# Two mixture-of-experts levels: chosen shares broadcast by DMA, constant part in the bias product, weights loaded a stage earlier

## What was changed

The shares are split in three column groups of one tile: all shares, the shares of the chosen experts (at column 8), and the shares of the others (from column 32). The tile is turned once. The chosen shares go to DRAM and come back by DMA, one row to 128 partitions, for each turn; they replace share and mask, since `share * relu(x W1 + b1)` is wanted of chosen experts only. Of the others the constant `relu(b1) @ W2` is added to b2 in one group of products at the level's start (`b2_rest`), and the bias product of each column block takes `b2_rest` and the whole turned tile. Relu reads the first layer's bank directly, the first layer has two sets of banks, the weights of level 0 load in `ln2` and those of level 1 in level 0, and level 1 adds its result to x and stores it by column block.

```diff
--- before.py
+++ after.py
@@ -1320,6 +1320,7 @@
         k_table = dram("k_table", (NP, C))
         v_table = dram("v_table", (NP, C))
         r_table = dram("r_table", (NP, 256))
+        chosen_0, chosen_1 = dram("chosen_0", (4, NP)), dram("chosen_1", (8, NP))
         table = dram("edge_table", (ST * P, FIELDS))
         s_table = dram("s_table", (ST * P, H))
         p_table = dram("p_table", (ST * P, H))
@@ -1380,12 +1381,7 @@
                       edge[:, :, :].rearrange("p t f -> p (t f)"), pos_i[:, :].bitcast(F32), scale, h_scale)
         att.close()
         g.end_phase()
-        layer_1(g, d, x, xn, lo_t, dst_t, tile_node, r_table)
-        with g.semaphore("result_out") as done, nc.Block() as block:
-            @block.sync
-            def _(sp):
-                sp.dma_start(out, x[:, :, :].rearrange("p k n -> p (k n)")).then_inc(done, 16)
-                sp.wait_ge(done, 16)
+        layer_1(g, d, x, xn, lo_t, dst_t, tile_node, r_table, chosen_0, chosen_1, out)
 
 
 W = 256
@@ -1964,7 +1960,7 @@
 SLOTS = 8
 
 
-def layer_1(g, d, x, xn, lo_t, dst_t, tile_node, r_table):
+def layer_1(g, d, x, xn, lo_t, dst_t, tile_node, r_table, chosen_0, chosen_1, out):
     nc = g.nc
     flat = lambda w: w[:, :, :].rearrange("p k n -> p (k n)")
     W = 257
@@ -2013,12 +2009,13 @@
     g.end_phase()
 
     with ExitStack() as s0:
-        y = s0.enter_context(nc.sbuf_tensor("e_y", [P, KC, NP], F32))
-        layer_norm(g, "ln2", x, xn)
-        g.end_phase()
-        experts(g, d, 0, 4, xn, y)
-        experts(g, d, 1, 8, y, xn)
-        on_vector(g, [lambda dve: dve.tensor_tensor(x[:, :, :], x[:, :, :], xn[:, :, :], ALU.add)])
+        later = expert_tiles(g, s0, 1, 8)
+        with ExitStack() as s1:
+            now = expert_tiles(g, s1, 0, 4)
+            layer_norm(g, "ln2", x, xn, loads=expert_loads(d, 0, now))
+            g.end_phase()
+            experts(g, 0, 4, xn, now, chosen_0, xn, next_loads=expert_loads(d, 1, later))
+        experts(g, 1, 8, xn, later, chosen_1, None, x=x, out=out)
 
 
 ...
-def experts(g, d, level, n_e, src, dst):
+def expert_tiles(g, scope, level, n_e):
+
+    def sb(name, shape):
+        return scope.enter_context(g.nc.sbuf_tensor(f"e{level}_{name}", shape, F32))
+
+    F = 256 // P
+    return (sb("wr", [P, KC, n_e]), sb("w1", [P, n_e, KC, 256]), sb("w2", [P, n_e, F, C]), sb("b1", [P, n_e * F]),
+            sb("b2", [n_e, C]))
+
+
+def expert_loads(d, level, tiles):
+    wr, w1, w2, b1, b2 = tiles
+    return [(wr[:, :, :].rearrange("p k n -> p (k n)"), d[f"e_Wr{level}"]),
+            (w1[:, :, :, :].rearrange("p e k n -> p (e k n)"), d[f"e_W1_{level}"]),
+            (w2[:, :, :, :].rearrange("p e k n -> p (e k n)"), d[f"e_W2_{level}"]),
+            (b1[:, :], d[f"e_b1_{level}"]), (b2[:, :], d[f"e_b2_{level}"])]
+
+
+def experts(g, level, n_e, src, tiles, chosen_d, dst, next_loads=(), x=None, out=None):
 
 
     nc = g.nc
     F = 256 // P
+    wr, w1, w2, b1, b2 = tiles
     with ExitStack() as s0:
         def sb(name, shape, dt=F32):
             return s0.enter_context(nc.sbuf_tensor(f"e{level}_{name}", shape, dt))
 
-        wr, w1, w2 = sb("wr", [P, KC, n_e]), sb("w1", [P, n_e, KC, 256]), sb("w2", [P, n_e, F, C])
-        b1, b2 = sb("b1", [P, n_e * F]), sb("b2", [n_e, C])
         prob, mask = sb("prob", [P, RT, n_e]), sb("mask", [P, RT, n_e])
         left, eq, prio = sb("left", [P, RT, n_e]), sb("eq", [P, RT, n_e]), sb("prio", [P, n_e])
         one = sb("one", [P, RT])
-        prob_t, mask_t = sb("prob_t", [n_e, NP]), sb("mask_t", [n_e, NP])
-        transfer(g, f"e{level}_in", [
-            (wr[:, :, :].rearrange("p k n -> p (k n)"), d[f"e_Wr{level}"]),
-            (w1[:, :, :, :].rearrange("p e k n -> p (e k n)"), d[f"e_W1_{level}"]),
-            (w2[:, :, :, :].rearrange("p e k n -> p (e k n)"), d[f"e_W2_{level}"]),
-            (b1[:, :], d[f"e_b1_{level}"]), (b2[:, :], d[f"e_b2_{level}"])])
+        CHOSEN, REST = 8, 32
+        K = REST + n_e
+        shares, shares_t = sb("shares", [P, RT, K]), sb("shares_t", [K, NP])
+        own_b1, b2_rest = sb("own_b1", [P, n_e, F, K]), sb("b2_rest", [K, C])
+        chosen = sb("chosen", [P, 2, n_e, 512])
+        relu, hid = sb("relu", [P, 2, F, 512]), sb("hid", [P, 2, F, 512])
+        b1_of = b1[:, :].rearrange("p (e f) -> p e f", f=F)
         products(g, f"e{level}_router", rows_of(wr, src),
                  lambda e, n, bank: e.tensor_copy(prob[:, n, :], bank))
         wide = lambda ap: ap.unsqueeze(2).broadcast_to([P, RT, n_e])
         on_vector(g, [
+            lambda dve: dve.memset(shares[:, :, :], 0.0),
+            lambda dve: dve.memset(own_b1[:, :, :, :], 0.0)] + [
+            (lambda dve, e=e: dve.tensor_scalar(own_b1[:, e, :, REST + e], b1_of[:, e, :], 0.0, None, ALU.max))
+            for e in range(n_e)] + [
             lambda dve: dve.tensor_reduce(one[:, :], prob[:, :, :], AX.X, ALU.max),
             lambda dve: dve.tensor_tensor(prob[:, :, :], prob[:, :, :], wide(one[:, :]), ALU.subtract)])
         on_scalar(g, f"e{level}_exp", [lambda act: act.activation(prob[:, :, :], prob[:, :, :], ACT.Exp)])
@@ -2320,46 +2339,68 @@
             lambda dve: dve.tensor_tensor(prob[:, :, :], prob[:, :, :], wide(one[:, :]), ALU.mult),
             lambda dve: dve.tensor_copy(left[:, :, :], prob[:, :, :]),
             lambda dve: dve.tensor_scalar(prio[:, :], g.numbers_f[:, 0:n_e], -1.0, float(n_e), ALU.mult, ALU.add),
-        ] + greatest(True) + greatest(False))
-        for name, rows, cols in (("p", prob, prob_t), ("m", mask, mask_t)):
-            transposes(g, f"e{level}_turn_{name}", [rows[:, i, :] for i in range(RT)],
-                       lambda j, n, cols=cols: cols[:, j * 4 * P:(j * 4 + n) * P].rearrange("e (n m) -> e n m", m=P))
-
-
-        turns = [(a, w, e) for a, w in COLS for e in range(n_e)]
-        p_all, m_all = sb("p_all", [P, 2, 512]), sb("m_all", [P, 2, 512])
-        masked, hid = sb("masked", [P, 2, F, 512]), sb("hid", [P, 2, F, 512])
+        ] + greatest(True) + greatest(False) + [
+            lambda dve: dve.tensor_copy(shares[:, :, 0:n_e], prob[:, :, :]),
+            lambda dve: dve.tensor_tensor(shares[:, :, CHOSEN:CHOSEN + n_e], mask[:, :, :], prob[:, :, :], ALU.mult),
+            lambda dve: dve.tensor_tensor(shares[:, :, REST:K], prob[:, :, :], shares[:, :, CHOSEN:CHOSEN + n_e],
+                                          ALU.subtract)])
+
+        turns = [(c, a, w, e) for c, (a, w) in enumerate(COLS) for e in range(n_e)]
         y_bank = [s0.enter_context(nc.psum_tensor(f"e{level}_y{m}", [P, 512], F32)) for m in range(KC)]
-        h_bank = [s0.enter_context(nc.psum_tensor(f"e{level}_h{f}", [P, 512], F32)) for f in range(F)]
-        spread = [s0.enter_context(nc.psum_tensor(f"e{level}_s{i}", [P, 512], F32)) for i in range(2)]
+        h_bank = [[s0.enter_context(nc.psum_tensor(f"e{level}_h{i}{f}", [P, 512], F32)) for f in range(F)]
+                  for i in range(2)]
         sem = {n: s0.enter_context(g.semaphore(f"e{level}_{n}")) for n in
-               ("spread", "copied", "hidden", "masked", "relu", "weighed", "summed", "stored")}
+               ("turned", "shares_in", "sent", "b2_summed", "b2_in", "hidden", "relu", "weighed", "summed", "stored",
+                "next", "out")}
+        chosen_in = [[s0.enter_context(g.semaphore(f"e{level}_chosen{i}{j}")) for j in range(n_e // 2)]
+                     for i in range(2)]
         block = s0.enter_context(nc.Block(no_gpsimd_drain=True))
+
+        @block.sync
+        def _(sp):
+            sp.wait_ge(sem["shares_in"], 1)
+            sp.dma_start(chosen_d, shares_t[CHOSEN:CHOSEN + n_e, :]).then_inc(sem["sent"], 16)
+            sp.wait_ge(sem["sent"], 16)
+            for c, (a, w) in enumerate(COLS):
+                if c >= 2:
+                    sp.wait_ge(sem["weighed"], (c - 1) * n_e)
+                for j in range(n_e // 2):
+                    for e in (2 * j, 2 * j + 1):
+                        sp.dma_start(chosen[:, c % 2, e, 0:w],
+                                     chosen_d[e:e + 1, a:a + w].partition_broadcast(P)).then_inc(chosen_in[c % 2][j], 16)
+                if c == 0:
+                    for to, of in next_loads:
+                        sp.dma_start(to, of).then_inc(sem["next"], 16)
+            if out is not None:
+                for c, (a, w) in enumerate(COLS):
+                    sp.wait_ge(sem["stored"], c + 1)
+                    sp.dma_start(out.rearrange("p (k n) -> p k n", k=KC)[:, :, a:a + w],
+                                 x[:, :, a:a + w]).then_inc(sem["out"], 16)
+                sp.wait_ge(sem["out"], 16 * len(COLS))
+            if next_loads:
+                sp.wait_ge(sem["next"], 16 * len(next_loads))
 
         @block.tensor
         def _(pe):
             def first_layer(n):
-                a, w, e = turns[n]
-                if n >= 1:
-                    pe.wait_ge(sem["copied"], n)
```

(69 more changed lines are left out.)

## The program it belongs to

```python
def _moe_level(x, Wr, W1, b1, W2, b2, k):            # experts per level: 4, then 8; k = 2
    probs = jax.nn.softmax(jnp.einsum('bsd,de->bse', x, Wr), axis=-1)
    _, top_idx = jax.lax.top_k(probs, k)
    dispatch = jax.nn.one_hot(top_idx, probs.shape[-1], dtype=x.dtype).sum(axis=-2)
    xm = x[:, :, None, :] * dispatch[..., None]
    h = jax.nn.relu(jnp.einsum('bsed,edf->bsef', xm, W1) + b1)
    y = jnp.einsum('bsef,efd->bsed', h, W2) + b2
    return jnp.sum(y * probs[..., None], axis=2)

def _L1_ffn_ref(...):
    h0 = _moe_level(x, Wr0, W1_0, b1_0, W2_0, b2_0, TOP_K)
    return _moe_level(h0, Wr1, W1_1, b1_1, W2_1, b2_1, TOP_K)
...
xn = _layernorm(x, axis=-1)
x = x + _L0_gnn_ref(xn, ...) + _L0_mix_ref(xn[None], ...)[0]     # graph attention, linear attention
x = x + _L0_ffn_ref(_layernorm(x, axis=-1)[None], ...)[0]        # LSTM over 1250 steps
xn = _layernorm(x, axis=-1)
x = x + _L1_gnn_ref(xn, ...) + _L1_mix_ref(xn[None], ...)[0]
x = x + _L1_ffn_ref(_layernorm(x, axis=-1)[None], ...)[0]
return x
```

## Baseline

| | us |
|---|---|
| median of 3 runs | 6788.02 (6785.9 to 6789.16) |
| the profiled execution's own time | 6793.63 |
| its span | 6791.9 |
| PE / DVE / ACT / POOL busy in the span | 5341.9 / 3854.4 / 1917.0 / 680.0 |

### Its profile

One profiled execution on the slowest core, in us unless ns is written; L12 is line 12 of the kernel. 1 busy time (PEld: TensorE's weight loads), 2 busy tenths in 40 slices (PEclk: granted clock), 3 DMA queues, 4 the chain that ended last, 5 costly groups with the idle time before them and its releaser, 6 DMA issues. The chain is left out here.

```text
span 6791.9 us, 407849 instructions
## 1 busy us (share of the span) xinstructions
PE 5341.9 (79%) x179409; PEld 3649.3 (54%) x179409; DVE 3854.4 (57%) x22435; ACT 1917.0 (28%) x8979; POOL 680.0 (10%) x716
## 2 busy tenths in 40 slices
PE   1688947789777888777887778877777777977798
PEld 1343424566555666555665566655555555543445
DVE  6408856566666666666666666666666665662112
ACT  1111058433333333333333333333333332101011
POOL 0635435100000000000000000000000000530000
PEclk7899979999999999999999999999999999997799
DMA  2225455201000000000000000000000001220100
GB/s 76 88 56 148 128 146 154 72 28 30 2 0 0 19 29 13 0 0 9 28 24 0 0 7 27 25 0 0 0 0 0 0 0 44 82 55 25 50 0 16
DMA packets 165413, 234.35 MB, mean 35 GB/s; under 512 B 89742, under 2 KB 128270, under 8 KB 161051
## 3 DMA queue, kind: packets, MB, share of 16 engines
q0 software_dynamic: 41952, 116.33, 6.2%
q1 hardware_dynamic: 123066, 112.80, 5.4%
HBM read 216.51 MB, written 12.55 MB: 34 GB/s over the span
## 5 line engine op out<-in xcount | busy, mean ns | idle before, releaser
L1611 PE MATMUL l_bank<-l_w,l_hp 128*32 128x128 f16 x160000 | 2499.2, 220 | 824.4 <-DVE l_hp L1896 782.4
L1611 PEld LDWEIGHTS l_bank<-l_w,l_hp 128*32 128x32 f16 x160000 | 2259.3, 97 | 1439.6 <-DVE l_hp L1896 1371.6
L1860 DVE STREAM_TRANSPOSE agg<-l_bank 128x128 f32<-128x128 f32 x2500 | 792.4, 317 | 1207.8 <-PE l_bank L1611 1039.1
L1736 ACT ACTIVATE l_th<-l_z 128x8 f32<-128x8 f32 x2500 | 523.7, 209 | 2184.3 <-DVE l_z L1866 2184.3
L1621 PE MATMUL l_spare<-l_w 128*2 128x512 f16 x12312 | 889.5, 379 | 17.6 <-issue 17.6
L2081 POOL DMA_INDIRECT ga_rows<-r_table,dst_t x176 | 167.2, 950 | 4664.7 <-DMA r_table<-c_r 4539.3
L1741 ACT ACTIVATE l_tc<-l_th 128x2 f32<-128x2 f32 x2500 | 490.8, 196 | 466.5 <-DVE l_th L1883 466.5
L1872 DVE SCALAR_TENSOR_TENSOR l_terms<-l_th 128x4 f32<-128x4 f32 x2500 | 357.0, 143 | 257.2 <-ACT l_th L1736 257.2
L1890 DVE TENSOR_TENSOR l_hp<-l_go,l_tc 128x2 f16<-128x2 f32 x2500 | 422.1, 169 | 132.2 <-ACT l_tc L1741 1.4
L1866 DVE TENSOR_REDUCE l_z<-agg 128x8 f32<-128x24 f32 x2500 | 446.4, 179 | 42.6
L1896 DVE TENSOR_TENSOR l_hp<-l_full,l_hp 128x2 f16<-128x2 f32 x2500 | 422.5, 169 | 44.1 <-DVE l_full L1891 0.6
(11 more groups left out here) (432 smaller groups left out, 5126.7 us busy)
## 6 DMA issues: line engine op xcount, KB each, us to landing
w<-in_g_W SPq DMA_DIRECT2D x128, 128.0 KB, 2.1
w<-in_l_Wx SPq DMA_DIRECT2D x128, 128.0 KB, 2.1
keys<-in_src_by_tile SPq DMA_DIRECT2D x7, 1344.0 KB, 6.6
e_w<-in_e_W SPq DMA_DIRECT2D x2, 4096.0 KB
wh<-in_l_Wh SPq DMA_DIRECT2D x1, 4096.0 KB, 17.5
late<-in_l_Wh SPq DMA_DIRECT2D x1, 4096.0 KB, 18.7
late<-in_l_Wx SPq DMA_DIRECT2D x1, 4096.0 KB, 13.1
w<-in_g_Wo SPq DMA_DIRECT2D x32, 128.0 KB, 2.3
```

The costliest lines, as they stand in the source:

```text
L1611: mm = pe.matmul(banks[par][q][32 * j:32 * j + 32, 0:128], hp[:, par, k, 30 - 30 * v:62 - 30 * v], w16[:, half, k, j, 256 * q + 128 * v:25 ...
L1736: act.activation(th[:, 2 * q:2 * q + 2, 1:], z[:, q, :].rearrange("p (j m) -> p j m", m=GATES), ACT.Tanh, scale=2.0 ** -Z_BITS).then_inc(s ...
L1860: dve.transpose(turn[:, par, q, :, 1:33], banks[par][q][:, 0:128].rearrange("p (m r) -> p m r", r=32)).then_inc(s_turned[q], 1)
```

## On the chip

The edit saved 1.7% of the run time.

| | before | after |
|---|---|---|
| median of 8 runs, us | 6789.74 (6782.97 to 6796.54) | 6671.98 (6666.32 to 6679.48) |
| ratio, 95% interval | | 0.9827 (0.9817 to 0.9838) |
| profiled execution: own time / span, us | 6793.63 / 6791.9 | 6664.37 / 6662.6 |
| last operation of layer norm `ln2` to the end, us | 652.9 | 529.5 |

The kernel became 118 us faster. The two profiled executions differ by 129 us, since the one of after had already come 5.9 us earlier to the end of `ln2`; the mixture levels alone differ by 123.4 us. The forecast was 6674 us.

The account below looks back on a forecast made before the run. TensorE was taken as the bound in the two mixture levels; 62 + 36 + 22 + 8 + 11 - 22 - 6 (small VectorE steps) = 111 us, about 114 with a slightly quicker second router, giving 6674 us, range 6655 to 6692.

Parts of the forecast that it names:

- the small f32 products: In each turn of both levels, four products spreading shares and mask go: 24 x 2.0 + 12 x 1.2 = 62 us gained.
- 36 us of weight loading: Ahead of the routers of levels 0 and 1, TensorE's waits for weight loads go: about 36 us gained.
- The end: At the program's end, the closing addition (5.49 us) and most of the 2.5 MB store behind it go: 11 us gained.
- The column switch: Where VectorE empties banks between column blocks, two sets of hidden banks should remove the stall: 7 and 4 us, 22 in all.
- the new products: For the constant part, 9 and 17 more products of 512 columns, two passes each, come in: 22 us lost.
- the transposes: In the two levels, half of the transposes go: 2 x 4 = 8 us gained.
- a broadcast of 20 us, longer than a turn: Strongest way to end slower: a broadcast row outlasts a 13.8 us turn, adding 216 us, about 6890 us; slower 0.02.

## Looking back

### Why the prediction was right, and where a step of it was not

**The main cause.** The kernel became 118 us faster (6789.7 to 6672.0 us) because TensorE bounds the two mixture levels and has fewer passes and fewer gaps there. The largest share is the small f32 products that spread shares and mask over the partitions, four passes in each of 36 turns. A turn of 512 columns fell from 15.84 to 13.73 us and one of 256 from 8.16 to 6.91, together 65.6 us. That the passes are the cause, and not the masking and copying taken off VectorE and ScalarE, is shown: with the products made again and unread, and nothing else given back, the turn was 15.84 us again and the kernel 67.6 us slower than the same kernel without them. The forecast had 62 us.

**The loads.** The forecast was that 36 us of weight loading leave the path (its own two terms, 13.8 and 23.2 us, add up to 37). The gaps shrank by 37.1 us; with both loads put back alone the kernel took 6705.9 us, 34 us more, and the time from the end of the layer norm to the end of the program grew by 39.3 us, 36.3 of them in these gaps. Level 0's turns run at 13.7 us beside 8 MB of loads, and the layer norm took 33.7 to 34.9 us with its load and without, so the places they went to cost nothing that the traces show.

**The end.** The addition and the 2.5 MB store in one piece were forecast at 11 us; between the last emptying and the end 14.9 us became 3.7. This was read from the two traces alone.

**The column switch: the size was right, the credit was not.** At a switch from one column block to the next VectorE copies the finished block out of four banks. The prediction said that two sets of first-layer banks remove the stall there, 22 us. By the time from the stalled turn's start to the next, over that of a clean switch, the stall was worth 7.0 us at each to 512 columns and 3.9 at each to 256, 21.8 in all; 20.1 came back, since in the changed kernel's profile the clock fell at one switch (1.7 us). But with one set of banks the kernel took 6675.0 us, 3 us more and within the spread, with no wait at any switch. What frees the banks is what changed. Before, the masking on VectorE freed them, and it queued behind the four copies; now the relu on ScalarE reads them, and ScalarE has nothing else to do at a switch. With one set, moving only that relu to VectorE brought TensorE waits of 3.4 to 3.9 us back at all four switches and cost 23 us (16.4 in the profile). So the step that failed was to credit the 22 us to a resource, the second set of banks, where an order of work on one engine had been undone already. Two sets with the relu on VectorE were not run; they might have removed the stall as well. In this kernel the second set is worth 3 us by the medians and 5.1 by the profiles, at the first two turns of each level, where the next first layer follows at once.

**The constant products and the start of a level.** This is where the sum was wrong. The forecast charged the new products 22 us at full clock and took 8 off for the transposes, +14. The part between the selection and the first turn grew by 20.2: the products took 28.9 us, since the first of them run at half clock, and the transposes gave back 8.8. The turns on the other hand fell by 98.5 us, not 84. Of these 14.5 us, 3.6 are the small products, a bit under-sized; the switches gave 1.9 less than forecast; and some 13 lie at the starts of the levels, which the forecast had at nothing. There the kernel before ran at the lower clock twice: in the first small products and the first 16 passes of the first layer, and again in the first second layer, with no idle TensorE in the trace ahead of it (timeline of the kernel before, then two windows of it; window, length, then busy time and instructions of PE, PEld, DVE, ACT, POOL, then PEclk, DMA share, GB/s):

```profile
6211.76 8.71 PE L2367 MATMUL e_y<-e_hid,e_w 128*128 128x512 f32 x16
...
6454.55 10.19 PE L2367 MATMUL e_y<-e_hid,e_w 128*128 128x512 f32 x16
```
```profile
6185.00:6200.00 15.00, 14.06 (x22) 5.54 (x23) 1.28 (x4) 1.09 (x2) 0.00 (x0) 0.68 0.00 0
...
6455.00:6470.00 15.00, 15.00 (x28) 5.92 (x28) 0.00 (x0) 1.09 (x2) 0.00 (x0) 0.81 0.00 0
```

The changed kernel takes 7.13 us for either of these second layers. The first low stretch, some 8 us over the two levels, is mostly moved and not saved: the constant products now meet it, 6.6 us over their full-clock price, and with them left out the first two turns took 2.96 and 2.7 us longer. The second, some 5 us, is gone, and no run shows why. With one set of banks it is back (8.83 and 8.72 us), there behind a TensorE wait of 1.36 us that the kernel before did not have.

**How much of the hit was luck.** In the profiles the levels gained 9 us more than forecast (123.4 against 114), in the main 14.5 too little credited to the turns against 6 too little charged for the constant products. The medians moved by 118 us, 4 more than forecast, and the runs of either kernel spread over 13 to 14 us. That 6674 came within 2 us of 6672 is luck; that it came within 10 is not, as the four large terms (62, 36, 22, 11) were read from rows of this kernel and measured 65.6, 37.1, 20.1 and 11.3.

**The broadcasts.** The way in which the kernel might have become slower was a broadcast of 20 us, longer than a turn. Such broadcasts did occur. In the changed kernel's trace the DMAs that read a row of shares into 128 partitions landed after (all 36 issues, where a landing is recorded):

```profile
DMA to landing us min/median/max: 2.7/3.9/23.1
```

The long ones, 22.4 and 23.1 us, are of the second column block of level 0, queued behind the 8 MB of level 1's weights (two of its four landings are not recorded here; without the constant products all four took 22.2 to 23.6 us). They kept nobody waiting because they are issued a whole column block ahead: the two landed by 6194.4 us, and the block's first share was read at 6249.8. So the forecast's condition for the loss, a broadcast longer than a turn, was too simple; it needs one that lands later than its block. VectorE's idle time ahead of its multiplication was ended by the relu each time that it is named (group view of the changed kernel, busy us and mean ns, then idle us and releaser):

```profile
L2454 DVE TENSOR_TENSOR e_hid<-e_relu,e_chosen 128x1024 f32<-128x1024 f32 (+1 forms) x36 | 37.7, 1046 | 345.8 <-ACT e_relu L2442 345.8
```

No run took the broadcasts away, so that they cost nothing is read from this trace, not tested.

### What to carry to other kernels

Where TensorE is busy throughout, count its passes, small contractions too: a pass of 512 columns over 4 or 8 partitions took as long as one over 128 (0.43 us each), so spreading a row over partitions by a product costs full passes, while the DMA broadcasts that replaced it showed no wait here. Before buying a second set of banks for a stall, look at what the engine that frees the first one does in the meantime; with that operation on an engine without a queue one set was enough here. When a transfer is put beside others, look at what queues behind it and when that is read: 8 MB of weights held broadcasts back for 22 us, and no wait came of it because their data was not needed for another 55. When work is added at the start of a stage, look at which clock it meets and who met that clock before.

### What was not expected of the hardware

TensorE's clock fell without any idle time ahead of it. In the changed kernel the windows at the first column switch of level 1 show it (same columns as the windows of the kernel before):

```profile
6485.00:6500.00 15.00, 15.00 (x36) 6.56 (x35) 3.72 (x6) 2.33 (x4) 0.00 (x0) 1.00 0.19 71
6500.00:6515.00 15.00, 15.00 (x31) 6.18 (x30) 1.12 (x1) 0.00 (x0) 0.00 (x0) 0.89 0.00 0
```

The granted clock is 0.89 in a window in which, as in the one ahead of it, TensorE was busy for all 15 us; it cost 1.7 us (the 16 passes of the second layer there took 8.83 us in the timeline, and 7.13 at the same switch of level 0). The profile with the loads put back has one such place in each level; those with one set of banks and without the constant products have none. The kernel before has its own, in the first second layer of each level (8.71 and 10.19 us). What brings it on stays open. Level 1's router, started 1.85 us after TensorE's last product, took 14.1 to 16.8 us in five profiles and 17.2 us after a long idle: in the changed kernel its first results came 0.9 us apart and the later ones 1.7, at a granted clock of 0.92 from 6324 to 6329 us and 0.50 after that, so the clock fell during the router and not ahead of it. The Trainium skill (TensorE: Matmul & The Clock Gate, Part 1: The HAM clock gate) says that the point at which the clock changes is not tied to the kernel's own start and varies from run to run, by half a microsecond either way in its measurement. The router's time agrees that it varies; its spread here, 2.7 us, is wider.
